# Attention product as three fp32r passes, with its two operands split into high and low parts

**Trace summary.** One profiled execution on the slowest core, in us unless ns is written; L12 is line 12 of the kernel. 1 busy time (PEld: TensorE's weight loads), 2 busy tenths in 40 slices (PEclk: granted clock), 3 DMA queues, 4 the chain that ended last, 5 costly groups with the idle time before them and its releaser, 6 DMA issues.

```text
span 259.1 us, 6040 instructions
## 1 busy us (share of the span) xinstructions
PE 247.5 (96%) x1804; PEld 232.5 (90%) x1804; DVE 172.9 (67%) x503; ACT 132.6 (51%) x343; POOL 143.0 (55%) x190
## 2 busy tenths in 40 slices
PE   8999999999999998999999969999999999999990
PEld 7998989988998997889999959999999999999990
DVE  0898698796776798469975434665556655436894
ACT  2745456665465544762433216766667666644320
POOL 8813778884554426777778603665666656630000
PEclk9999999999999999999999979999999999999996
DMA  6999990000000038993565535666765542217934
GB/s 232 383 381 384 335 183 2 0 3 0 0 3 0 1 82 301 300 413 148 161 202 180 186 85 163 189 194 198 198 190 166 166 145 90 96 61 256 396 160 162
DMA packets 29302, 44.01 MB, mean 170 GB/s; under 512 B 7083, under 2 KB 22136, under 8 KB 29016
## 3 DMA queue, kind: packets, MB, share of 16 engines
q1 hardware_dynamic: 23080, 26.25, 33.8%
q0 software_dynamic: 3792, 10.43, 10.7%
q10 hardware_dynamic: 2400, 6.97, 8.0%
HBM read 26.99 MB, written 18.77 MB: 177 GB/s over the span
## 4 chain that ended last, share of the span: by engine, by line
PE 62%; POOL 13%; DVE 11%; issue 5%; DMA 4%; ACT 2%; SPq 1%; DVEq 0%; ACTq 0%; POOLq 0%
PE quad L794 17%; POOL tokens_by_expert L482 12%; PE result L595 10%; PE quad L574 8%; PE result L802 8%; PE turned L783 4%; PE quad L729 3%; PE turned L586 3%; DMA attn_w<-in_wq_t 2%; PE turned L562 2%; PE turned L729 2%; DVE probs L1115 2%; DVE x_all L1425 1%; PE quad L548 1%; PE result L639 1%
## 5 line engine op out<-in xcount | busy, mean ns | idle before, releaser
L523 POOL DMA_INDIRECT results<-expert_bufs,keep x47 | 45.1, 959 | 38.6 <-ACT expert_bufs L1019 38.6
L794 PEld LDWEIGHTS quad<-expert_bufs,rows 128*128 128x128 f32 x376 | 50.4, 196 | 2.3
L794 PE MATMUL quad<-expert_bufs,rows 128*128 128x128 f32 x376 | 50.6, 279 | 0.0
L482 POOL DMA_INDIRECT tokens_by_expert<-rows,pos x32 | 32.3, 1010 | 10.5 <-issue 7.6
L595 PE MATMUL result<-vo_sb,pt_sb 128*128 128x256 f32 (+1 forms) x160 | 37.7, 382 | 0.3 <-DVE x_all L1150 0.2
L1403 DVE TENSOR_TENSOR expert_bufs<-expert_bufs,quad 128x128 f32<-128x128 f32 x47 | 13.5, 288 | 30.9 <-ACT expert_bufs L1012 30.9
L595 PEld LDWEIGHTS result<-vo_sb,pt_sb 128*128 128x128 f32 (+1 forms) x160 | 29.6, 190 | 4.7 <-issue 0.7
L729 PE MATMUL quad<-x2t_high,wsi_high 128*128 128x256 f32 x112 | 32.3, 289 | 0.0
L729 PE MATMUL quad<-x2t_high,wsi_low 128*128 128x256 f32 x112 | 31.6, 282 | 0.0
L729 PE MATMUL quad<-low,wsi_high 128*128 128x256 f32 x112 | 31.2, 279 | 0.0
L802 PE MATMUL result<-we_sb,expert_bufs 128*128 x94 | 28.1, 380 | 0.0
(11 more groups left out here) (202 smaller groups left out, 578.8 us busy)
## 6 DMA issues: line engine op xcount, KB each, us to landing
we_sb<-in_w_expert ACTq DMA_DIRECT2D x4, 1536.0 KB, 8.0
expert_bufs<-tokens_by_expert SPq DMA_DIRECT2D x47, 130.0 KB, 2.2
tokens_by_expert<-filler SPq DMA_DIRECT2D x1, 3968.0 KB, 23.5
tokens_by_expert<-tokens_by_expert SPq DMA_DIRECT2D x16, 130.0 KB
rows<-in_x_t SPq DMA_DIRECT2D x4, 512.0 KB, 11.0
rows<-results SPq DMA_DIRECT2D x4, 512.0 KB, 7.5
we_sb<-results SPq DMA_DIRECT2D x4, 512.0 KB, 8.1
x_all<-in_x SPq DMA_DIRECT2D x3, 512.0 KB, 11.4
```

What stands on the lines that cost most here:

```text
L482: pool.indirect_dma_start(xs_dram, bass.IndirectOffsetOnAxis(pos[:, c, t:t + 1], 0), rows0[:, t, :], None).then_inc(scattered[g][c], 16)
L523: pool.indirect_dma_start(results_dram, bass.IndirectOffsetOnAxis(keep[:, t, 0:1].bitcast(U32), 0), ys[:, t % YS_RING, :], None).then_inc( ...
L794: last = mm(quad[:, 0, t % 2, part * P:(part + 1) * P], w_in[:, t % W_RING, c:c + P], xst[:, t % 2, k, :], start=(k == 0), stop=(k == KD - 1))
```

**Timings so far.**

| | before |
|---|---|
| median of 3 runs | 262.32 us (261.79 to 262.79) |
| profiled execution | 261.02 us, span 259.1 us |
| mean granted clock of TensorE | 0.986 |
| busy: TensorE matmul | 247.5 us (96%) |
| busy: VectorE | 172.9 us (67%) |
| busy: ScalarE | 132.6 us (51%) |
| busy: GpSimd | 143.0 us (55%) |
| `attend` matmuls (L595), 160 records | 37.7 us busy |

**Task.**

```python
def reference(x, ctx_1024, ...):                 # x (2,1024,256), ctx (2,77,256), 8 heads of 64
    x = x + xattn(_layernorm(x), ctx_1024)        # below
    x = x + ffn(_layernorm(x))                    # 16 experts, top 2, and a shared expert
    return x

def xattn(x, context):
    q, k, v = split_heads(x @ Wq), split_heads(context @ Wk), split_heads(context @ Wv)
    sim = einsum('bhid,bhjd->bhij', q, k) * scale
    out = einsum('bhij,bhjd->bhid', softmax(sim), v)
    return merge_heads(out) @ Wo + bo
```

**Modification.** The turned probabilities and the folded values are each kept as a high part rounded to fp32r and the rest, also fp32r, and `attend` adds three products (high by high, high by low, low by high). For the probabilities ScalarE writes the high part from PSUM and VectorE the rest, also from PSUM; `turned` is free again when both have read it. For the folded values ScalarE casts `vo_sb` and GpSimd subtracts, three parts per batch, those of batch 1 in steps 1 to 3. VectorE does the residual ahead of the maxima, the splits of the shared weights move to steps 4 to 9, and the third part of the expert weights is loaded after the last `attend`.

```diff
-        pt_sb = sb("pt_sb", [P, KC, P])
+        pt_high = sb("pt_high", [P, KC, P], F32R)
+        pt_low = sb("pt_low", [P, KC, P], F32R)
...
-        SPLIT_STEPS = len(ws_slices) - 1
-        SPLITS = [range(0, 2)] + [range(n, n + 1) for n in range(2, len(ws_slices))]
+        VO_PARTS = ((0, 3), (3, 4), (4, 5)), ((0, 2), (2, 4), (4, 5))
+        SPLITS = [(0,), (), (), ()] + [(n,) for n in range(1, len(ws_slices))]
+        SPLIT_STEPS = len(SPLITS)
...
+            def vo_rest(b, part):                                     # GpSimd
+                c0, c1 = VO_PARTS[b][part]
+                here = lambda w: w[0:KEYS[c1 - 1], b, c0:c1, :]
+                pool.wait_ge(S["vo_high_set"], b * len(VO_PARTS[0]) + part + 1)
+                pool.tensor_tensor(here(vo_low), here(vo_sb), here(vo_high).bitcast(F32), ALU.subtract).then_inc(S["vo_split"], 1)
...
             normalize(0, 0)
+            for part in range(3):
+                vo_rest(0, part)
...
+                if 1 <= t <= 3:
+                    vo_rest(1, t - 1)
...
+                if t % TB == 0:
+                    pe.wait_ge(S["vo_split"], (t // TB + 1) * len(VO_PARTS[0]))
                 for c in range(KC):
-                    last = mm(result_x, pt_sb[0:KEYS[c], c, :], vo_sb[0:KEYS[c], t // TB, c, :],
-                              start=(c == 0), stop=(c == KC - 1))
+                    for a, b in PASSES:
+                        last = mm(result_x, (pt_high, pt_low)[a][0:KEYS[c], c, :], (vo_high, vo_low)[b][0:KEYS[c], t // TB, c, :],
+                                  start=(c == 0 and (a, b) == PASSES[0]), stop=(c == KC - 1 and (a, b) == PASSES[-1]))
...
+            def vo_high_out(b, part):                                 # ScalarE
+                c0, c1 = VO_PARTS[b][part]
+                act.wait_ge(S["bo_set"], b + 1)
+                act.wait_ge(S["vo_set"], b * (KC - 1) + c1 - 1)
+                copy(vo_high[0:KEYS[c1 - 1], b, c0:c1, :], vo_sb[0:KEYS[c1 - 1], b, c0:c1, :]).then_inc(S["vo_high_set"], 1)
...
             def pt_out(t):
                 act.wait_ge(S["pt_in_ps"], t + 1)
-                copy(pt_sb[:, 0:KC - 1, :].rearrange("p c k -> p (c k)"), turned[:, 0, :])
-                copy(pt_sb[0:KEYS[-1], KC - 1, :], turned[0:KEYS[-1], 1, 0:P]).then_inc(S["pt_set"], 1)
+                if t >= 1:
+                    act.wait_ge(S["attn_in_ps"], t)
+                copy(pt_high[:, 0:KC - 1, :].rearrange("p c k -> p (c k)"), turned[:, 0, :]).then_inc(S["pt_high_set"], 1)
+                copy(pt_high[0:KEYS[-1], KC - 1, :], turned[0:KEYS[-1], 1, 0:P]).then_inc(S["pt_high_set"], 1)
...
+            def pt_rest(t):                                           # VectorE
+                dve.wait_ge(S["pt_high_set"], 2 * t + 1)
+                v.tensor_tensor(pt_low[:, 0:KC - 1, :].rearrange("p c k -> p (c k)"), turned[:, 0, :],
+                                pt_high[:, 0:KC - 1, :].rearrange("p c k -> p (c k)").bitcast(F32), ALU.subtract)
+                dve.wait_ge(S["pt_high_set"], 2 * t + 2)
+                v.tensor_tensor(pt_low[0:KEYS[-1], KC - 1, :], turned[0:KEYS[-1], 1, 0:P],
+                                pt_high[0:KEYS[-1], KC - 1, :].bitcast(F32), ALU.subtract).then_inc(S["pt_set"], 1)
...
             def step(t):                                              # VectorE
                 softmax = t + 2 < T
                 second = 1 <= t <= T
+                if second:
+                    residual(t - 1)
                 if softmax:
                     maxima(t + 2)
                     shift(t + 2)
-                if second:
-                    residual(t - 1)
+                if t < T:
+                    pt_rest(t)
```

More of the change, by code:

```diff
@@ L118, in build @@
             filler = early_sb("filler", [P, D])
+            early_sb("unused_too", [P, E * EW - 2 * B * KC * D - KD * 2 * SHID - SJ * D - B * KD * HM - D])
+            vo_high = early_sb("vo_high", [P, B, KC, D], F32R)
+            vo_low = early_sb("vo_low", [P, B, KC, D], F32R)
         low = sb("low", [P, KD * T * P + SJ * D], F32R)
@@ L245, in build @@
         names = """kv_w_in wv_in wq_in wo_in bo_in wr_in ws_in we_in rows_filled filler_set blocks_cleared
-            ident_cleared ident_set kt_in_ps kt_set vt_in_ps vt_set g_in_ps g_high_set g_set vo_in_ps vo_set bo_set
+            ident_cleared ident_set kt_in_ps kt_set vt_in_ps vt_set g_in_ps g_high_set g_set vo_in_ps vo_set vo_high_set vo_split bo_set
             dve_link pool_link consts_set
             var1_set rstd1_set wq_mean_set wq_set xt_high_set xt_set scores_in_ps max_found shifted exps_set summed recip_set probs_set
-            pt_in_ps pt_set attn_in_ps x2_set stats2_set moments2_set var2_set rstd2_set offset2_set
+            pt_in_ps pt_high_set pt_set attn_in_ps x2_set stats2_set moments2_set var2_set rstd2_set offset2_set
             xn2_set xn2t_in_ps xn2t_set
@@ L888, in _ @@
             g_out(3)
+            for part in range(3):
+                vo_high_out(0, part)
             vo_out(KC + 1)
@@ L926, in load_expert_weights @@
                     act.wait_ge(S["rows_filled"], 32)
+                if n == 2:
+                    act.wait_ge(S["attn_in_ps"], T)
                 share = slice(n * (E // WE_PARTS), (n + 1) * (E // WE_PARTS))
@@ L945, in step @@
                     nc.scalar.activation(silu_seed[:, :], exponent[:, :], ACT.Silu)
-                if t >= T - 3:
+                if T - 3 <= t <= T - 2:
                     load_expert_weights(t - T + 3)
@@ L952, in step @@
                         split_high(n)
+                if 1 <= t <= 3:
+                    vo_high_out(1, t - 1)
             def split_high(n):
@@ L983, in _ @@
             apply2(T - 2)
+            load_expert_weights(2)
             load_expert_weights(3)
```

**Effect.** The edit cost 2.8% of the run time.

| | before | after |
|---|---|---|
| median | 262.56 us (261.79 to 263.27, 4 runs) | 269.33 us (267.94 to 270.77, 4 runs) |
| ratio to before | 1 | 1.0279 (95%: 1.0219 to 1.0339) |
| span of the profiled execution | 259.1 us | 267.6 us |
| mean granted clock of TensorE | 0.986 | 0.985 |

What follows compares the result with a forecast made beforehand. Ordinary steps were to be bound by a loop closing on VectorE, 4.8 us against 4.63. The sum 1.2 + 4 + 1.5 - 0.9, some 5 to 6 us, passes to the end: 267.0 us, range 262.5 to 271.0.

Steps and rivals of the forecast that it cites:

- the steps with router logits: Two attention steps with logits: bound by TensorE, so they win 0.45 us each, the -0.9 in the sum.
- The product gets shorter: Attention product: fifteen fp32r matmuls at 0.113 us, 1.70 us plus some 0.17 us fill against 2.32, 0.45 us less per step.
- The subtraction's size: Added VectorE subtraction from PSUM, between transposes and product: 0.69 and 0.27 us, 0.9 us per step, close to VectorE's idle time.
- The loop: Ordinary steps: residual 0.33, maxima 0.82, shift 0.71, subtractions 0.9, hand-overs 0.2, product 1.87; 4.8 us against 4.63, closing on VectorE.
- Ordinary steps together: Ordinary attention steps: each loses 0.1 to 0.2 us, the 1.2 us in the sum.
- Steps that VectorE was said to bound already: Five or six steps with statistics or choice of experts: already run on VectorE, lose 0.7 to 0.9 us each, 4 in sum.
- The end of attention: Second-last attention step: adds a wait for its transposes, about 1.5 us; 5 to 6 us lost by the end of attention.
- the prediction's own sum: Attention as a whole: 1.2 + 4 + 1.5 - 0.9, some 5 to 6 us slower by its end.
- It goes through to the end: GpSimd's row scatters after attention: they are on the chain, so the attention delay of 5 to 6 us reaches the end.
- What was forecast to be free: Splitting the folded values: fits in idle time of ScalarE and GpSimd and costs little.
- The strongest way to the other side: Subtractions wholly overlap the scores product; ten of sixteen steps shrink by 0.45 us, giving 258.5 us; chance of faster 0.15.

**Why the prediction was right, and the step of it that failed.**

The direction and the main mechanism were right: the subtraction on VectorE costs more than the shorter product gives back. The forecast was 267.0 us, the measured time 269.33. One term of its sum had the wrong sign (the steps with router logits, 0.9 us won where 1.6 us were lost with the steps behind them), and one was too large (4 us where 2.8 were lost), so the sum came near in part by luck.

The main cause is the added subtraction on VectorE, 0.80 us in each of sixteen steps. With it made for the first tile alone, and all else of the change kept, the kernel took 258.79 us and its ratio to the kernel before was 0.9904; with it, 1.0279. With the product back in fp32 and the subtraction made for the first tile alone it was 0.9998.

- **The product gets shorter.** Forecast: 0.45 us less per step, from fifteen matmuls at 0.113 us. Measured: in the trace of the kernel without the subtraction the ordinary step is 4.20 us against 4.63 before, 0.43 less. The Trainium skill says in "FP8 and Floating Point Precision" that true fp32 makes four passes through the array; the traces agree roughly: an fp32 matmul of 256 columns takes 0.432 us from start to start (two records of 0.216 us), 3.8 times the 0.113 us of an fp32r one.
- **The subtraction's size.** Forecast: 0.69 and 0.27 us, by a line through rows for 616 and 256 columns. Measured: 0.68 and 0.28 us, 0.80 us together up to the start of the next instruction, as each one starts 0.08 us before the one ahead of it ends. The Trainium skill gives (N + 151) / 0.96 ns for an fp32 tensor_tensor add ("VectorE: DVE Perf Modes", in the section on the TRN2 errata), from which an estimate for N of 512 and 128 is 0.69 and 0.29 us; the trace of the subtraction agrees within 0.01 us, with one operand in PSUM.
- **The loop.** Forecast: product, residual, maxima, shift, subtractions, 4.8 us against 4.63. Measured: 4.88 us, each link released by the one before. Two terms were off in opposite directions: the product takes 2.05 us in this loop, not 1.87, and the subtractions 0.80, not 0.9. The forecast also said that the loop closes because the residual now comes first; with the old order, maxima and shift before the residual, the step was 4.86 us and the kernel took 1.0292 of the time before, so that was not needed. That the product's length is in the loop was shown by an fp32 product in the changed kernel: 5.28 us per step, 272.19 us in all.
- **Wait and load.** VectorE has no slack behind the loop either: with the subtraction made but not waited for, the step was 4.42 us with VectorE full. So of the 0.68 us that the subtraction costs an ordinary step (4.20 to 4.88), 0.46 is the wait and 0.22 VectorE's load. Over all steps up to step 13, the last one with a shift, it is the other way round: of the 8.6 us that the subtraction costs (70.00 against 61.37), 6.5 stay when nothing waits for the subtraction's result.
- **Ordinary steps together.** Forecast: 0.1 to 0.2 us each, 1.2 us in some eight. Measured from shift to shift: 0.07 to 0.30 us each, 1.1 us in five.
- **Steps that VectorE was said to bound already.** Forecast: five or six steps with statistics or the choice of experts, 0.7 to 0.9 us each, 4 us together. Measured from shift to shift, after less before, for the four of them ahead of the last shift (VectorE's subtraction of the maxima, made last in step 13): 0.67, 0.46, 0.79 and 0.63 us, 2.6 us together. What the rest of the choice lost lies behind the last shift, some 0.3 us after the shorter product is taken off, which makes 2.8 us. This term was too large: in the trace of the kernel before two of the four steps took 4.62 and 4.64 us, the length of an ordinary step, and VectorE still had idle time in them (0.37 and 0.20 us ahead of the shift).
- **The steps with router logits: the step of the prediction that failed.** It took them as bound by TensorE and let them win 0.45 us each, 0.9 us. They lost 0.42 and 0.36 us, and the two steps that follow them, which transpose the logits, 0.40 and 0.38, 1.6 us in all. Both the logits and their transposes wait for another instruction of VectorE, the rest of the turned rows (L1211), which now stands behind the subtraction in VectorE's order:

```profile
58.88 0.80 DVE probs L1157
59.68 0.60 DVE pt_low L1138
...
60.47 0.34 DVE low L1211
...
60.86 1.56 PE result L657 x6
62.42 1.79 PE result L613 x15
...
66.99 0.34 DVE low L1211
...
67.38 0.42 PE result L665 x4
67.79 1.98 PE result L613 x15
```

  These are rows of the chain of waits of the changed kernel (L657 are the logits, L665 their transposes, L613 the product). TensorE ends its scores and stands idle 1.62 us, until 60.86. The kernel before waited for the same instruction (L1169 there), but only 0.28 us. The row of the changed kernel, then that of the kernel before:

```profile
60.86 0.40 PE L657 MATMUL result<-x2t_high,wr_high 128*17 128x512 f32 x1 [1.62 <-DVE low L1211]
```

```profile
57.74 0.40 PE L639 MATMUL result<-x2t_high,wr_high 128*17 128x512 f32 x1 [0.28 <-DVE low L1169]
```

  Without the subtraction the two steps with logits took 5.72 and 5.75 us against 6.10 before, near the win that was forecast; with the subtraction made but not waited for they took 6.51 and 6.52, as in the changed kernel (6.52 and 6.46). So it is the place in VectorE's order that costs them, and not the product's wait.

- **The end of attention.** Forecast: 1.5 us for the wait of the second-last step for its transposes. Measured: from the end of that step's product to the second scatter 4.54 us against 2.98, 1.6 us; with the 0.3 us above it is 1.8 us between the last shift and the second scatter. In all the attention ended 7.2 us later (second scatter at 112.16 against 105.00 us), where 5 to 6 were forecast: the logits steps make the difference, partly made up by the term for the steps said to be VectorE's. The forecast of 267.0 us is also a us below the prediction's own sum, as 262.3 and 5.8 are 268.1.
- **It goes through to the end.** The scatters take the same 42.11 us from the second to the last in both traces (112.16 to 154.27, 105.00 to 147.11). Behind them the profiled run lost another us from the last scatter to the first load (3.72 against 2.73 us); no run isolates this one.
- **What was forecast to be free was.** The split of the folded values, made by ScalarE and GpSimd, cost nothing that can be measured: with it kept, the product in fp32 and the subtraction made for the first tile alone, the ratio was 0.9998 (0.9971 to 1.0026). The strongest way to the other side gave 258.5 us for a subtraction wholly hidden; ten steps of 0.45 us off 262.3 make 257.8. The kernel without the subtraction measured 258.79 us, 260.0 by its ratio, but it leaves the subtraction out and does not hide it, so it does not test that way.

**What to carry to other kernels.**

A product in three reduced passes moves work from TensorE to whatever engine makes the low part, and that work lands between the producer and the product: add it to the helper engine's step before counting TensorE's gain. Here 0.45 us of product was bought with 0.8 us of VectorE, which had 1.04 us idle in an ordinary step, and even so it lost: the loop of waits ran through the new instruction, and other steps had less idle time or none. Check each later instruction in the helper's fixed order too: the logits waited for one that merely stood behind the new one, and taking the product's own wait away left 6.5 of the 8.6 us that the subtraction cost up to the last shift.

**What was not expected of the hardware.**

In one kernel the subtraction was made on VectorE as before, but the product did not wait for it. The steps up to the last shift became 2.1 us shorter, and no change of the whole time can be told: 269.13 us, ratio 1.0312 against 1.0279. TensorE's next idle stretch had grown. With 2.70 us idle ahead of it, the product of tile 14 ran at a granted clock of 0.50 (1.2 GHz) and took 3.17 us; with 1.45 us, or with small matmuls in the gap, the clock was 1.00 (2.4 GHz) and it took 1.9 and 1.8 us. The Trainium skill ("TensorE: Matmul & The Clock Gate", "What's actually happening") describes a clock that is at 1.2 GHz after the engine was idle; the traces agree. It also says, of the matmuls at the low clock after a kernel's start, that the same kernel measures different numbers of them, as 6, 11 or 14. That is not shown here; what the traces show to vary is the clock behind an idle stretch: behind 2.58 us of idle time ahead of the logits of step 6, two kernels with the same work up to there had the clock at 0.50 and at 1.00.
